# Second attention layer: exponentials transposed undivided, sums by a product with ones, the quotient taken on the product with V

**Trace summary.** How to read it: one execution, slowest core, us unless ns; L and a number is a source line. 1 busy time by engine, 2 the same in 40 slices (tenths; PEclk the granted TensorE clock), 3 DMA queues, 4 the chain that set the end, 5 groups by cost and what they waited for, 6 DMA issues and landing times.

```text
span 77.1 us, 1304 instructions; the slowest of 8 cores (76.1 to 77.1 us)
## 1 busy us (share of the span) xinstructions
PE 67.9 (88%) x432; PEld 43.7 (57%) x432; DVE 56.0 (73%) x106; ACT 49.1 (64%) x102; POOL 24.8 (32%) x49
## 2 busy tenths in 40 slices
PE   5999989659599999999799987989999998997950
PEld 2333756436264558774676845758887674854510
DVE  4353888993955149598999999999997468369620
ACT  1577599795361172999899996869943269129500
POOL 7930007572899640343000004334123005002200
PEclk9999999999999999999999999999999999999999
DMA  1899998950000000014434000000000000000001
GB/s 18 222 168 295 287 266 154 185 71 10 0 0 0 4 0 0 0 39 100 112 68 102 0 0 0 0 4 0 8 0 0 0 0 0 0 0 0 0 0 34
DMA packets 2902, 4.14 MB, mean 54 GB/s; under 512 B 880, under 2 KB 2448, under 8 KB 2768
## 3 DMA queue, kind: packets, MB, share of 16 engines
q1 hardware_dynamic: 2704, 4.00, 23.1%
q10 hardware_dynamic: 192, 0.06, 0.3%
HBM read 3.21 MB, written 0.07 MB: 43 GB/s over the span
## 4 chain that ended last, share of the span: by engine, by line
PE 57%; DVE 14%; issue 13%; ACT 10%; POOL 2%; POOLq 1%; DVEq 0%; ACTq 0%
PE PSUM L634 7%; PE PSUM L433 5%; PE PSUM L514 5%; DVE HST L1143 4%; PE PSUM L483 4%; PE PSUM L836 3%; PE PSUM L444 3%; PE PSUM L790 3%; PE PSUM L474 3%; PE PSUM L612 3%; PE PSUM L502 3%; PE PSUM L818 2%; PE PSUM L594 2%; DVE MN L1186 2%; PE PSUM L828 2%
## 5 line engine op out<-in xcount | busy, mean ns | idle before, releaser
L1092 DVE TENSOR_TENSOR MB<-PSUM,WX 128x1024 f32<-128x1024 f32 x9 | 10.6, 1220 | 3.3 <-ACT WX L870 2.5
L1143 DVE TENSOR_TENSOR_SCAN HST<-DA,DBX 128x512 f32<-128x512 f32 x10 | 12.4, 1237 | 0.5 <-ACT DA L946 0.3
L634 PE MATMUL PSUM<-HC,WIDE 128*128 128x256 f32 x40 | 10.2, 382 | 0.0
L612 PE MATMUL PSUM<-BC,SELBC 128*128 128x256 bf16 x40 | 6.8, 273 | 1.4 <-DVE DBX L1129 0.5
L634 PEld LDWEIGHTS PSUM<-HC,WIDE 128*128 128x128 f32 x40 | 6.9, 190 | 1.0 <-DVE HC L1159 0.2
L870 ACT ACTIVATE WX<-PSUM 128x512 f32<-128x512 f32 x9 | 5.2, 594 | 3.1 <-PE PSUM L474 3.0
L333 POOL TENSOR_TENSOR HS<-AB,HS 64x256 f16<-64x256 f32 x7 | 4.6, 672 | 7.3 <-DVE HS L1083 7.1
L1129 DVE TENSOR_TENSOR DBX<-PSUM,U 128x512 f32<-128x512 f32 x10 | 6.7, 666 | 0.0
L433 PE MATMUL PSUM<-WARM 128*128 128x512 bf16 x14 | 5.7, 524 | 0.9 <-POOL WARM L309 0.9
L1154 DVE TENSOR_TENSOR HC<-HST,PSUM 128x512 f32<-128x512 f32 x9 | 6.1, 674 | 0.0
L612 PEld LDWEIGHTS PSUM<-BC,SELBC 128*128 128x128 f16 x40 | 3.4, 97 | 4.5 <-DVE HC L1154 1.2
(11 more groups left out here) (197 smaller groups left out, 149.4 us busy)
## 6 DMA issues: line engine op xcount, KB each, us to landing
WIDE<-in_wide SPq DMA_DIRECT2D x1, 1216.0 KB, 10.5
SMALLW<-in_small SPq DMA_DIRECT2D x1, 416.0 KB, 12.2
DTG<-DT SPq DMA_DIRECT2D x6, 64.0 KB, 2.0
U<-UP SPq DMA_DIRECT2D x6, 64.0 KB, 2.1
SELBC<-in_selbc SPq DMA_DIRECT2D x1, 256.0 KB, 12.2
FIRST<-in_first SPq DMA_DIRECT2D x1, 252.0 KB, 3.0
SELXY<-in_selxy SPq DMA_DIRECT2D x1, 192.0 KB, 3.9
SELPH<-in_selph SPq DMA_DIRECT2D x1, 192.0 KB, 4.2
```

What stands on the lines that cost most here:

```text
L612: mm = pe.matmul(bank(to)[:, j * L:(j + 1) * L], SELBC[:, SJ * t + SU * u + j, :], scan_order(BC[:, g, :], g), start=True, stop=True)
L634: mm = pe.matmul(to, WIDE[:, W_SUMC if g < NG else W_SUMH, :], scan_order(HC[:, n % 2, j, :], g), start=(n == 0 and j == 0), stop=last)
L1092: dve.tensor_tensor(MB[:, t % M_RING, :, :], bank(HAT_BANKS[t % 2] + 1, 2).rearrange("p (c n) -> p c n", c=NC2), WX[:, t % 2, :].unsqueeze ...
L1143: dve.tensor_tensor_scan(HST[:, i, :, :].rearrange("p s n -> p (s n)"), DA[:, n % DA_RING, :, :].rearrange("p s n -> p (s n)"), DBX[:, i, ...
```

**Old kernel.**

| | before |
|---|---|
| time, median of 3 runs | 78.85 us (78.84 to 79.1) |
| time of the profiled execution | 78.94 us |
| its span | 77.1 us |
| PE busy, share of the span | 67.9 us, 88% |
| DVE busy, share | 56.0 us, 73% |
| ACT busy, share | 49.1 us, 64% |
| granted TensorE clock in all 40 slices | 9 (90% or more) |
| one record of L836, the product with V | 379 ns |
| start of the first scores of the second layer | 68.39 us |
| start of the store of the output | 74.76 us |

**Reference program.**

```python
def _L3_conv_ref(x, wq, bq, wk, bk, wv, bv, gamma):      # x: (16, 32, 16, 16), float32
    xf = x.reshape(N, C, H * W)                          # 32 channels, 256 positions
    q = jnp.einsum('dc,nci->ndi', wq, xf) + bq[None, :, None]
    k = jnp.einsum('dc,nci->ndi', wk, xf) + bk[None, :, None]
    v = jnp.einsum('dc,nci->ndi', wv, xf) + bv[None, :, None]
    scores = jnp.einsum('nci,ncj->nij', q, k)
    attn = jax.nn.softmax(scores, axis=-1)
    out = jnp.einsum('ncj,nij->nci', v, attn).reshape(N, C, H, W)
    return gamma[0] * out + x
```

**Patch.** The first layer keeps its form. In the second, ScalarE takes the exponentials without summing them, TensorE turns them undivided, and multiplies the turned block twice: with a 128x32 tile of ones, which puts each query's sum on every one of the image's 32 output partitions (bank 3), and with V (bank 1). VectorE takes the reciprocal of the 64x256 sums, multiplies the product with V by gamma and by it, and adds x. GpSimd fills the tile of ones early in the kernel.

```diff
+            pool.memset(ONES[:, :], 1.0).then_inc(keys_one, 1)
...
-            for a in range(2):
-                for b in range(NB):
-                    pool.wait_ge(rc_ready, NC2 * (NB * a + b) + 1)
-                    pool.tensor_scalar(PN[a][:, b, 0, :], PB[a][:, b, 0, :], RC[:, a, b, 0:1], col(AG + a), ALU.mult,
-                                       ALU.mult).then_inc(share_pool, 1)
+            for b in range(NB):
+                pool.wait_ge(rc_ready, NC2 * b + 1)
+                pool.tensor_scalar(PN[:, b, 0, :], PB[0][:, b, 0, :], RC[:, b, 0:1], col(AG), ALU.mult, ALU.mult).then_inc(share_pool, 1)
...
+                def turn(b, ch, src):
+
+                    for m in range(NC2):
+                        mm = pe.transpose(bank(B_PT[b][m])[:, ch * P:(ch + 1) * P], src[:, b, ch, m * P:(m + 1) * P], WIDE[:, W_ID, :])
+                    return mm
+
+                def products_v(b):
+
+                    for m in range(NC2):
+                        pe.wait_ge((pt_act, pt_dve)[m], NB * a + b + 1)
+                        mm = pe.matmul(bank(B_AV)[of_image(b), 0:L], VT[a][:, m, of_image(b)], PT[a][:, b, m, :],
+                                       start=(m == 0), stop=(m == NC2 - 1))
+                    return mm
+
+                def sums(b):
+
+                    for m in range(NC2):
+                        pe.wait_ge((pt_act, pt_dve)[m], NB * a + b + 1)
+                        mm = pe.matmul(bank(B_SUM)[of_image(b), 0:L], ONES[:, :], PT[a][:, b, m, :],
+                                       start=(m == 0), stop=(m == NC2 - 1))
+                    return mm
...
+                else:
+                    for b in range(NB):
+                        for ch in range(NC2):
+                            if (b, ch) == (NB - 1, 0):
+                                keep_warm(1, B_PT[1][0])
+                                pe.wait_ge(v_ready, 2)
+                            pe.wait_ge(exp_ready, NC2 * (NB + b) + ch + 1)
+                            mm = turn(b, ch, PB[1])
+                        mm.then_inc(turned, 1)
+                    sums(0)
+                    products_v(0)
+                    sums(1).then_inc(sums_done, 1)
+                    products_v(1).then_inc(av_done, 1)
...
+                            act.activation(PB[1][:, b, ch, :], bank(B_S[b][ch])[:, 0:L], ACT.Exp, bias=MN[:, 1, b, ch:ch + 1],
+                                           scale=-1.0).then_inc(exp_ready, 1)
...
-            plus_x(1)
+            for b in range(NB):
+                for ch in range(NC2):
+                    least(1, b, ch)
+            keep_turned(1, 0)
+            keep_turned(1, 1)
+
+            dve.wait_ge(sums_done, 1)
+            dve.reciprocal(RCS[:, :], bank(B_SUM)[0:HALF, 0:L]).then_inc(rcs_ready, 1)
+            dve.wait_ge(av_done, 2)
+            dve.wait_ge(rcs_ready, 1)
+            dve.scalar_tensor_tensor(AVN[:, :], bank(B_AV)[0:HALF, 0:L], COLS[0:HALF, AG + 1:AG + 2], RCS[:, :], ALU.mult,
+                                     ALU.mult).then_inc(avn_ready, 1)
+            dve.wait_ge(avn_ready, 1)
+            dve.tensor_tensor(X2[2][0:HALF, :], AVN[:, :], X2[1][0:HALF, :], ALU.add).then_inc(xo_ready, 1)
```

More of the change, by code:

```diff
@@ L157, in build @@
         NBQ = sb("NBQ", [HALF, 2])
-        MN, SUM, RC = (sb(n, [P, 2, NB, NC2]) for n in ("MN", "SUM", "RC"))
+        MN = sb("MN", [P, 2, NB, NC2])
+        SUM, RC = (sb(n, [P, NB, NC2]) for n in ("SUM", "RC"))
         PB = [sb(f"PB{a}", [P, NB, NC2, L]) for a in range(2)]
-        PN = [sb(f"PN{a}", [P, NB, NC2, L]) for a in range(2)]
+        PN = sb("PN", [P, NB, NC2, L])
         PT = [sb(f"PT{a}", [P, NB, NC2, L]) for a in range(2)]
+        ONES, RCS, AVN = sb("ONES", [P, C]), sb("RCS", [HALF, L]), sb("AVN", [HALF, L])
         WARM = sb("WARM", [P, 1], bf16)
@@ L187, in build @@
         B_QK, B_AV, B_S, B_V, B_PT = (3, 3), 1, ((0, 5), (4, 1)), 2, ((6, 7), (5, 2))
+        B_SUM = 3
         B_WARM, B_WARM_ATT = 2, 7
@@ L194, in build @@
          hi_ready, lo_ready, xhat_done, wx_ready, yhat_done, m_ready, gather_done, yg_ready, wdt_done,
-         wdt_ready, x1_ready, x1q_ready, rows_zero, ysc_ready, ld_convx, bc_first, bc_mid0) = sems(
+         wdt_ready, x1_ready, x1q_ready, keys_one, sums_done, rcs_ready, avn_ready, rows_zero, ysc_ready, ld_convx, bc_first, bc_mid0) = sems(
             "bn_ve bn_sd bn_ready off_done py_ready pyc_ready pyh_ready z_done z_ready z_last zl_ready selp_done abs_ready hat_ready minus_hat hi_ready lo_ready "
-            "xhat_done wx_ready yhat_done m_ready gather_done yg_ready wdt_done wdt_ready x1_ready x1q_ready rows_zero ysc_ready ld_convx bc_first bc_mid0")
+            "xhat_done wx_ready yhat_done m_ready gather_done yg_ready wdt_done wdt_ready x1_ready x1q_ready keys_one sums_done rcs_ready avn_ready rows_zero ysc_ready ld_convx bc_first bc_mid0")
         (pads_zero, first_zero, cw_ready, mcw_ready, diag_ready, dcenter_ready, dsum_ready, conv_done, ill_done, mix_done, xdw_ready,
@@ L324, in _ @@
             pool.wait_ge(rows_zero, 5)
+            pool.memset(ONES[:, :], 1.0).then_inc(keys_one, 1)
+            pool.wait_ge(keys_one, 1)
             def high_halves(c):
@@ L805, in _ @@
                 mm.then_inc(v_done, 1)
-                keep_warm(1 + a, B_WARM_ATT)
[L809 to L820, removed]
-                if a == 0:
+                def turn(b, ch, src):
[14 more added lines that the diff above has]
+                    return mm
+                keep_warm(1 + a, B_WARM_ATT)
+                if a == 0:
+                    for b in range(NB):
+                        if b:
+                            keep_warm(1, B_PT[1][0])
+                        for ch in range(NC2):
+                            if (b, ch) == (NB - 1, 0):
+                                pe.wait_ge(v_ready, 1)
+                            pe.wait_ge((share_pool, share_dve)[ch], b + 1)
+                            mm = turn(b, ch, PN)
+                        mm.then_inc(turned, 1)
                     for b in range(NB):
@@ L831, in _ @@
                     mm.then_inc(qk_done, 1)
[L833 to L838, removed]
+                    for b in range(NB):
+                        mm = products_v(b)
+                    mm.then_inc(av_done, 1)
+                else:
+                    for b in range(NB):
+                        for ch in range(NC2):
+                            if (b, ch) == (NB - 1, 0):
+                                keep_warm(1, B_PT[1][0])
+                                pe.wait_ge(v_ready, 2)
+                            pe.wait_ge(exp_ready, NC2 * (NB + b) + ch + 1)
+                            mm = turn(b, ch, PB[1])
+                        mm.then_inc(turned, 1)
+                    sums(0)
+                    products_v(0)
+                    sums(1).then_inc(sums_done, 1)
+                    products_v(1).then_inc(av_done, 1)
         @block.scalar
@@ L1021, in _ @@
                         act.wait_ge(min_ready, NC2 * (NB * a + b) + ch + 1)
-                        act.activation(PB[a][:, b, ch, :], bank(B_S[b][ch])[:, 0:L], ACT.Exp, bias=MN[:, a, b, ch:ch + 1],
-                                       scale=-1.0, accum_out=SUM[:, a, b, ch:ch + 1]).then_inc(exp_ready, 1)
+                        if a == 0:
+                            act.activation(PB[0][:, b, ch, :], bank(B_S[b][ch])[:, 0:L], ACT.Exp, bias=MN[:, 0, b, ch:ch + 1],
+                                           scale=-1.0, accum_out=SUM[:, b, ch:ch + 1]).then_inc(exp_ready, 1)
+                        else:
+                            act.activation(PB[1][:, b, ch, :], bank(B_S[b][ch])[:, 0:L], ACT.Exp, bias=MN[:, 1, b, ch:ch + 1],
+                                           scale=-1.0).then_inc(exp_ready, 1)
                 act.wait_ge(v_done, a + 1)
@@ L1168, in _, with new_k @@
             dve.tensor_tensor(GM[:, :], bank(B_YM)[:, 0:L], SZME[:, :], ALU.mult).then_inc(gm_ready, 1)
[L1169 to L1176, removed]
+            def new_k(a):
                 dve.wait_ge(qk_done, a + 1)
@@ L1179, in _ @@
                     .then_inc(k_ready, 1)
[L1180 to L1213, removed]
-            plus_x(1)
+            def least(a, b, ch):
+                dve.wait_ge(s_done, NC2 * (NB * a + b) + ch + 1)
+                dve.tensor_reduce(MN[:, a, b, ch:ch + 1], bank(B_S[b][ch])[:, 0:L], AX.X, ALU.min).then_inc(min_ready, 1)
@@ new lines, in divisor, with shares, keep_turned @@
+            def divisor(b, ch):
+                dve.wait_ge(exp_ready, NC2 * b + ch + 1)
+                dve.reciprocal(RC[:, b, ch:ch + 1], SUM[:, b, ch:ch + 1]).then_inc(rc_ready, 1)
+            def shares(b, ch):
+                dve.wait_ge(rc_ready, NC2 * b + ch + 1)
+                dve.tensor_scalar(PN[:, b, ch, :], PB[0][:, b, ch, :], RC[:, b, ch:ch + 1], col(AG), ALU.mult, ALU.mult)\
+                    .then_inc(share_dve, 1)
+            def keep_turned(a, b):
+                dve.wait_ge(turned, NB * a + b + 1)
```

(18 more changed lines are left out.)

**After the run.** New time over old: 1.0267, so slower.

The kernel became slower: 81.12 us (median of 4 runs, 80.6 to 81.16) against 78.84 us (median of 4, 78.79 to 79.1). The medians differ by 2.3 us. The ratio is that of the means, 81.00 and 78.90 us: 1.0267 with a 95% interval of 1.022 to 1.0315, or 2.1 us with an interval of 1.7 to 2.5 us. It is smaller because one of the four runs took 80.6 us.

The account below looks back on a forecast made before the run. The second layer's single chain through all engines was taken to bound the kernel. Matmuls 1.3 us later, net of the 0.55 gain, plus VectorE's quotient gave +1.8, 80.6 us; a long reciprocal gave 82.0; forecast 80.9, range 80.1 to 82.2.

Parts of the forecast that it names:

- two branches: VectorE's reciprocal of the 64x256 sums: hidden under the product, kernel 80.6 us; or ending last, kernel 82.0 us, chance 0.4.
- The gain ahead of the transposes: Second layer: image 1's transposes wait for V's copy instead of GpSimd's share, start at about 71.55, gain 0.55 us.
- the step that failed: TensorE, second layer: all sixteen records follow one another, 0.21 us within an image, ending at 75.55 against 74.27, 1.3 us later.
- the likelier branch: VectorE's reciprocal of the 64x256 sums is an ordinary operation of some 0.45 us, hidden under the product with V.
- the first branch: Reciprocal hidden under the product with V: VectorE's addition ends at about 76.5 instead of 74.73, +1.8 us, kernel 80.6.
- Seen from the second: VectorE's reciprocal costs eight times a copy, about 2.2 us, and ends near 76.9; kernel 82.0 us, chance 0.4.
- The operation with gamma and the quotient: VectorE behind the product with V: one operation like the 0.47 us of L1060, ahead of the 0.42 us addition.
- The way to a faster kernel: Second layer's sums and product overlap at 0.1 us per record, product ends near 73.9, kernel about 78.4; faster 0.04.

**Why the prediction was right, and which of its terms were not.**

The forecast was 80.9 us (80.1 to 82.2), slower with a chance of 0.93; the time was 81.12 us. The direction held. The size held too, but in part by luck: the forecast had two branches, 80.6 us with a reciprocal hidden under the product with V and 82.0 us with one that ends last, and 80.9 us was put between them. The reciprocal did end last, and in that branch the time was forecast 0.9 us too long; 80.9 us came close because, seen from the other branch, two errors of opposite sign nearly cancelled.

**The main cause.** The change trades work that VectorE, ScalarE and GpSimd did ahead of the transposes for work behind them, and in this layer everything stands in one chain up to the store. The parts below are differences in the stretch from the layer's first score matmul to the issue of the store, which grew from 6.37 to 8.43 us. What the change takes away is worth 0.67 us: with the undivided transposes alone the kernel took 78.27 us, against 78.98 for the kernel before beside it. What it puts in costs 1.21 us for the four matmuls with ones, 1.00 us for the part of the reciprocal that outlasts the product with V, and 0.52 us for the operation that applies gamma and the quotient, 2.73 us in all. Each was shown by leaving it out: with a copy in place of the reciprocal the kernel took 80.13 us; without reciprocal and without the matmuls with ones 78.76; without the operation as well 78.27. The matmuls alone are dearer than the whole gain: with the copy, which hid under the product, the kernel was still 1.4% slower than before.

**The gain ahead of the transposes: right, a little small.** The forecast was 0.55 us, measured 0.68. The step was that the transposes of the second image would wait for the copy of V and no longer for GpSimd's multiplication. They do: they start 0.05 us behind that copy. The four exponentials, which have no sums to be read out any more, take 1.64 us instead of 1.85, and the copy ended 0.30 us earlier instead of the 0.25 assumed.

**The matmuls: the step that failed.** The forecast was that all sixteen records of sums and products, two for each matmul, would follow one another, fourteen of the steps at 0.21 us, and end 7.16 us behind the first scores. The end was at 6.45. The distance of 0.21 us within one image was right: the products with V of image 0 start at 73.07 and 73.29, the sums of image 1 at 73.08 and 73.32. But these two rows of starts lie side by side. Image 0 writes output partitions 0 to 31 and image 1 partitions 32 to 63, and their matmuls ran at the same time, though they stand one behind the other in the program. The four records of image 1's sums thus took hardly any time of their own: from the first record to the last's end it was 75.00 - 72.19 = 2.81 us instead of 3.42, and the matmuls cost 1.2 us, where the forecast had 1.83 (1.28 with the gain of 0.55 taken off). The Trainium skill ("TensorE: Matmul & The Clock Gate", "Part 3: Packing small matmuls — row/col tiling") says that tiles at different positions of the array work concurrently. The trace agrees, with starts 0.01 and 0.03 us apart.

The trace of the kernel before had shown this already. Its first attention layer has the same products with V (L836), and ahead of them in the program those for queries and keys (L828), which write two groups of 32 partitions for each image:

```profile
66.00 1.17 PE L828 MATMUL PSUM<-PT,VT 128*32 128x256 f32 x12
66.89 0.38 PE L836 MATMUL PSUM<-PT,VT 128*32 128x256 f32 x1
67.00 0.39 PE L828 MATMUL PSUM<-PT,VT 128*32 128x256 f32 x2
67.11 0.38 PE L836 MATMUL PSUM<-PT,VT 128*32 128x256 f32 x1
67.22 0.39 PE L828 MATMUL PSUM<-PT,VT 128*32 128x256 f32 x2
```

Two L828 records together take 0.39 us, where one record takes 0.38, and image 0's L836 records run among image 1's L828 records. In the second layer, counted as the forecast counted, the eight records of the product with V would take 6 x 0.21 + 0.1 + 0.38 = 1.74 us, and they took 1.59. A view from 73.61 us on, and the copy ahead of it, show what kept that overlap short:

```profile
72.79 0.39 ACT L1030 ACTIVATE PT<-PSUM 128x256 f32<-128x256 f32 x1 [0.62 <-PE PSUM L818]
...
73.22 1.05 PE L836 MATMUL PSUM<-PT,VT 128*32 128x256 f32 x5
```

Image 1's first record starts at 73.22, 0.04 us behind the end of this copy of its turned half, so it ran beside the last of image 0's four. With twice as many records of image 0 in front, the copy no longer holds image 1 back. In the changed kernel it ended at 72.29 + 0.38 = 72.67, and image 1's sums started at 73.08, beside image 0's products and behind all of image 0's sums. No run shows what held them for these 0.41 us; the order in the program would explain it.

**The reciprocal: the likelier branch was the wrong one.** With a chance of 0.6 the reciprocal of the 64x256 sums was taken for an ordinary operation of 0.45 us that hides under the product with V; with 0.4 for one of 2.2 us that ends last. It took 1.75 us and ended last, 0.92 us behind the product; with a little more time up to the operation behind it, that made the 1.00 us. The row with one element per partition (159 ns) could not tell, as was said: at 6.2 ns an element, the first is lost beside the fixed part. The reciprocal of half as many sums settles it, with 948 ns for 64x128: (1750 - 948) / 128 = 6.3 ns for each element, and (948 - 159) / 127 = 6.2. The copy of the same 64x256 took 417 ns. The Trainium skill ("VectorE: DVE Perf Modes", "First, the fixed hardware budget") gives the reciprocal's iterative divide a repeat count of 8. The traces agree in so far as the reciprocal costs several times a copy for each element; as an estimate, 6.2 ns against (417 - 159) / 255 = 1.0 ns, if the copy has the same fixed part, which is about six times and not eight. They do not show the count.

**The sum.** The branch with a hidden reciprocal gave +1.8 us, the other +3.1, and in the trace the stretch grew by 2.06 us. Seen from the first branch, the product ended 0.7 us sooner than forecast and the reciprocal held the end 1.0 us beyond it: 1.8 - 0.7 + 1.0 = 2.1, two errors that nearly cancel. Seen from the second, the mechanism was the right one and both terms were too large: the sums were complete 0.7 us sooner than forecast (5.60 us behind the first scores, not 6.3), and the reciprocal was shorter by 0.45 us.

**The operation with gamma and the quotient: right.** Forecast at 0.47 us from one of the same kind, it took 0.475 us and put 0.52 into the stretch, with the handover between it and the addition.

**The way to a faster kernel** was that sums and products would overlap fully, at 0.1 us a record, with the product at its end near 73.9 and the kernel at 78.4 us. They overlapped across images only, and not within one. The sum was wrong as well: it left out the operation with gamma and the quotient. With its 0.47 us the addition would have ended near 74.9 against 74.73 before, and the kernel would have stood near 79.0 us, which is not faster.

**What to carry to other kernels.**

A normalisation that is moved behind a product saves what stood ahead of it, but what it costs behind must be summed on the same chain: here 0.67 us were saved and 2.73 put in. A reciprocal is cheap on a column of sums (159 ns for 128x1) and dear on a full tile (1750 ns for 64x256), so look at how many elements per partition are left once the sums have been spread over the outputs. When small matmuls are added at the end of a chain, count them by the output partitions that they write, by their order in the program and by when their operands are there. Here those of the same 32 partitions stood in line. Those of the other 32 ran beside them only where the order brought them together, so the sixteen records took as long as about twelve in a row, and not as long as each image's eight. And look in the trace at hand for two matmuls that already write different partitions: here they stood there, side by side.

**What the runs showed of the hardware that was not expected.**

- VectorE's reciprocal of float32 took 6.2 to 6.3 ns for each element per partition: 159 ns for 1 (from SBUF), 948 ns for 128 and 1750 ns for 256 (from PSUM). A copy of 256 from PSUM took 417 ns.
- Float32 matmuls of 128x256 with 32 output partitions, two records each, followed one another at 0.21 us a record when they wrote the same partitions, and ran side by side with those that wrote the next 32, starts 0.01 to 0.03 us apart, even where the program has both of image 0's product matmuls ahead of image 1's sums. Of the sixteen records, the four of image 1's sums ran beside the four of image 0's products; the first four and the last four had no partner. Whether another order of the four groups would pair all of them was not tried.
